# The order of the work behind the attention: other planned durations, and one priority per kind and part of the work

### What is the reference?

```python
x = x + _layernorm(_L0_attn_ref(_layernorm(x), wq, wk, wv, wo))          # 32 heads of 16, rotary, causal
x = x + _layernorm(_L0_ffn_ref(_layernorm(x), gate_w, up_w, down_w, gate_a, gate_b, up_a, up_b, down_a, down_b))
x = x + _layernorm(_L1_attn_ref(_layernorm(x), Win, bin, ...))           # the mixer, below
x = x + _layernorm(_L1_ffn_ref(_layernorm(x), w1, s1, w2, s2, w3, s3))   # weights packed in 4 bits

def _L0_ffn_ref(...):                 # hidden 1376, rank 16; _matmul_lora = x @ w.T + (x @ a.T) @ b.T
    hidden = silu(_matmul_lora(x, gate_w, gate_a, gate_b)) * _matmul_lora(x, up_w, up_a, up_b)
    return _matmul_lora(hidden, down_w, down_a, down_b)

def body(h, p):                       # the mixer: 4 such layers on 64 channels, between Win and Wout
    y = silu(layernorm(h, l1w, l1b))
    y = sconv(y, pr + 1j * pi, lr + 1j * li)      # a recurrence along the sequence
    h = h + y * scl
    y = silu(einsum('blf', layernorm(h, l2w, l2b), w1) + b1_)
    return h + einsum('bld', y, w2) + b2_

def _L1_ffn_ref(...):
    W1, W3, W2 = dequant_q40(w1, s1), dequant_q40(w3, s3), dequant_q40(w2, s2)
    return (silu(x @ W1.T) * (x @ W3.T)) @ W2.T
```

### What was edited?

No instruction is added or taken out. The scheduler gets other durations for many kinds of steps (a few shown below; the default `lag` is 0.07 us in place of 0.15), and `URGENT` has a number for each kind of step and part (block `s` and half `ch`), over 150 keys, where it had 20 for whole parts. The steps split during the attention are the same in both. The numbers are in us of supposed time to the end; they only decide between ready steps that could begin at the same time.

```diff
-        def put(engine, us, *event, after=(), rank=1, lag=0.15):
+        def put(engine, us, *event, after=(), rank=1, lag=0.07):
...
-            put("DVE", 0.78, "x_sum", s, tau, ...
+            put("DVE", 0.95 if s < 2 else 0.75, "x_sum", s, tau, ...
...
-                put("PE", 0.7, "xt", s, tau, ...
+                put("PE", 0.45, "xt", s, tau, ...
...
-                    put("PE", 1.05, "win", tau, ...
+                    put("PE", 0.5, "win", tau, ...
...
-            put("DVE", 1.25, "h_stats", ch, n, k, after=(source,), rank=0)
+            put("DVE", 1.45, "h_stats", ch, n, k, after=(source,), rank=0)
...
-                put("PE", 1.35, "wout", tau, ...
+                put("PE", 0.75, "wout", tau, ...
...
-                    put("PE", 0.4, "merged", m, after=(("side_lo", 2), ("merge", m - 1), ("lora_x", 0)), rank=0)
+                    put("PE", 0.26, "merged", m, after=(("side_lo", 2), ("merge", m - 1), ("lora_x", 0)), rank=0)
...
-                    main(0.235 * len(parts_of(s, part)), "gate_up", s, ch, m, g, part, ...
+                    main(0.2285 * len(parts_of(s, part)), "gate_up", s, ch, m, g, part, ...
...
-                main(0.71, "down", s, ch, gq, j, m, ...
+                main(0.69, "down", s, ch, gq, j, m, ...
...
-        put("ACT", 2.8, "decay", after=(("full", 1, 0, 1),), rank=3)
+        put("ACT", 1.5, "decay", after=(("full", 1, 0, 1),), rank=3)
...
-                put("DVE", 2.2, "turns", l, k, ...
+                put("DVE", 3.1, "turns", l, k, ...
...
-        put("DVE", 3.2, "scales", ...
+        put("DVE", 1.1, "scales", ...
...
-        URGENT = {('boundary', 0, 0): 9, ('boundary', 1, 0): 387, ('boundary', 1, 1): -19, ('boundary', 2, 0): 48, ('boundary', 2, 1): 43, ('boundary', 3, 0): -31,
-                  ('boundary', 3, 1): -139, ('dequant', 0, 0): -9, ('evict', 0, 0): 238, ('ffn', 1, 0): -44, ('ffn', 1, 1): 32, ('ffn', 3, 0): -133,
-                  ('ffn', 3, 1): 43, ('lora', 0, 0): 296, ('mixer', 0, 0): 344, ('mixer', 1, 0): 23, ('weights', 1, 0): -155, ('weights', 1, 1): -54,
-                  ('weights', 3, 0): -86, ('weights', 3, 1): -189}
+        URGENT = {('active', 0): -694, ('active', 1): 1283, ('affine', 0): 230, ('affine', 1): 1653, ('bout_hi',): 136,
...
+                  ('full', 3, 1): -816, ('gate', 0): 650, ('gate', 1): 1212, ('gate_up', 1, 0): 235, ('gate_up', 1, 1): -411,
...
+                  ('lora_xh',): 774, ('merge',): 1087, ('merged',): 1046, ('mixer_in',): 134, ('o_hi',): -340, ('o_lo',): -282,
...
+                  ('w_in', 1, 0): -1015, ('w_in', 1, 1): -893, ('w_in', 3, 0): 657, ('w_in', 3, 1): -517, ('w_lo', 1, 0): -1169,
+                  ('w_lo', 1, 1): -123, ('w_lo', 3, 0): -335, ('w_lo', 3, 1): 586, ('win', 1, 0): 483, ('win', 1, 1): 1198, ('wo',): -439,
...
         def part_of(what, *i):
-            if what in ("q_in", "q_shift", "q_scale", "q_keep"):
-                return "dequant", 0, 0
-            if what in ("w_in", "w_hi", "w_lo"):
-                return "weights", i[0], i[1]
...
+            if what in ("win", "wout"):
+                return what, 1 + (what == "wout"), i[0] // TB
+            if what in ("w_in", "w_hi", "w_lo", "gate_up", "silu", "full", "h_hi", "h_lo", "down"):
+                return what, i[0], i[1]
...
+            return (what,)
```

More of the change, by code:

```diff
@@ L364, in boundary @@
             ch, rank = tau // TB, int(s < 2)
-            put("DVE", 1.0, "y_stats", s, tau, after=(ready,), rank=rank)
+            put("DVE", 1.1, "y_stats", s, tau, after=(ready,), rank=rank)
             put("POOL", 0.9, "y_rstd", s, tau, after=(("y_stats", s, tau),), rank=0)
@@ L369, in boundary @@
                 put("POOL", 0.8, "y_off", tau, after=(("y_rstd", s, tau), ("offsets", ch)), rank=0)
-            put("DVE", 0.78, "x_sum", s, tau, after=(("y_rstd", s, tau),) if s < 3 else (("y_scale", tau), ("y_off", tau)), rank=rank)
+            put("DVE", 0.95 if s < 2 else 0.75, "x_sum", s, tau, after=(("y_rstd", s, tau),) if s < 3 else (("y_scale", tau), ("y_off", tau)), rank=rank)
             if s < 3:
@@ L374, in boundary @@
                 put("ACT", 0.82, "xn", s, tau, after=(("x_rstd", s, tau), xn_free(s, tau), *([("wo", FIRST_WO[-1])] if s == 0 else [])))
-                put("PE", 0.7, "xt", s, tau, after=(("xn", s, tau), *xt_bank_free(s, tau)), rank=0)
+                put("PE", 0.45, "xt", s, tau, after=(("xn", s, tau), *xt_bank_free(s, tau)), rank=0)
                 if s == 1:
                     put("ACT", 0.65, "xt_mix", s, tau, after=(("xt", s, tau), ("win", tau - 2)), rank=0)
-                    put("PE", 1.05, "win", tau, after=(("xt_mix", s, tau), ("merge", NM - 1), ("lora_x", 1), *([("h_zero", ch, 0)] if tau % TB == 2 else [])), rank=0)
+                    put("PE", 0.5, "win", tau, after=(("xt_mix", s, tau), ("merge", NM - 1), ("lora_x", 1), *([("h_zero", ch, 0)] if tau % TB == 2 else [])), rank=0)
                 else:
@@ L386, in norm @@
             source = (("h_zero", ch, k) if n == 0 else ("h_conv", ch, n - 1, k) if n % 2 else ("h_mlp", ch, n - 1, k))
-            put("DVE", 1.25, "h_stats", ch, n, k, after=(source,), rank=0)
+            put("DVE", 1.45, "h_stats", ch, n, k, after=(source,), rank=0)
             put("POOL", 1.15, "h_rstd", ch, n, k, after=(("h_stats", ch, n, k),), rank=0)
             put("ACT", 0.65, "h_norm", ch, n, k, after=(("h_rstd", ch, n, k),), rank=0)
-            put("PE", 0.3, "h_turn", ch, n, k, after=(("h_norm", ch, n, k),), rank=0)
+            put("PE", 0.2, "h_turn", ch, n, k, after=(("h_norm", ch, n, k),), rank=0)
         def mixer(ch):
@@ L399, in mixer @@
                     put("ACT", 0.47, "active", ch, n, k, after=(("h_turn", ch, n, k),), rank=0)
-                    put("DVE", 0.4, "cos_in", ch, n, k, after=(("active", ch, n, k), ("turns", l, 1)), rank=0)
+                    put("DVE", 0.52, "cos_in", ch, n, k, after=(("active", ch, n, k), ("turns", l, 1)), rank=0)
                     put("POOL", 0.6, "sin_in", ch, n, k, after=(("active", ch, n, k), ("turns", l, 1)), rank=0)
@@ L405, in mixer @@
                     put("POOL", 0.6, "cos_out", ch, n, k, after=(("cos_scan", ch, n, k),), rank=0)
-                    put("DVE", 0.45, "sin_out", ch, n, k, after=(("sin_scan", ch, n, k),), rank=0)
-                    put("PE", 0.65, "h_back", ch, n, k, after=(("cos_out", ch, n, k), ("sin_out", ch, n, k), ("scales",)), rank=0)
+                    put("DVE", 0.5, "sin_out", ch, n, k, after=(("sin_scan", ch, n, k),), rank=0)
+                    put("PE", 0.45, "h_back", ch, n, k, after=(("cos_out", ch, n, k), ("sin_out", ch, n, k), ("scales",)), rank=0)
                     put("DVE", 0.28, "h_conv", ch, n, k, after=(("h_back", ch, n, k),), rank=0)
@@ L414, in mixer @@
                     put("DVE", 0.3, "affine", ch, n + 1, k, after=(("h_turn", ch, n + 1, k),), rank=0)
-                    put("PE", 0.7, "up", ch, n + 1, k, after=(("affine", ch, n + 1, k), *up_bank_free(ch, n + 1, k)), rank=0)
+                    put("PE", 0.6, "up", ch, n + 1, k, after=(("affine", ch, n + 1, k), *up_bank_free(ch, n + 1, k)), rank=0)
                     for f in range(2):
                         put("ACT", 0.45, "gate", ch, n + 1, k, f, after=(("up", ch, n + 1, k), *([("gate", ch, n + 1, k, 0)] * f)), rank=0, lag=0.15 * f)
-                    put("PE", 1.0, "h_down", ch, n + 1, k, after=(("gate", ch, n + 1, k, 1),), rank=0)
+                    put("PE", 0.88, "h_down", ch, n + 1, k, after=(("gate", ch, n + 1, k, 1),), rank=0)
                     put("DVE", 0.28, "h_mlp", ch, n + 1, k, after=(("h_down", ch, n + 1, k), ("h_bias", ch, n + 1, k)), rank=0)
@@ L424, in mixer @@
             for tau in range(TB * ch, TB * ch + TB):
-                put("PE", 1.35, "wout", tau, after=(("bout_lo",), ("affine", ch, n, tau % TB // 2), *wout_bank_free(tau)), rank=0)
+                put("PE", 0.75, "wout", tau, after=(("bout_lo",), ("affine", ch, n, tau % TB // 2), *wout_bank_free(tau)), rank=0)
                 boundary(2, tau, ("wout", tau))
@@ L469, in products @@
                     start = [("w_lo", s, ch, m, g), *turned_tiles(s - 1, ch), *free] if part == 0 else []
-                    main(0.235 * len(parts_of(s, part)), "gate_up", s, ch, m, g, part, after=start + [("lora_x", ch)] * (s == 1 and part == 2))
+                    main(0.2285 * len(parts_of(s, part)), "gate_up", s, ch, m, g, part, after=start + [("lora_x", ch)] * (s == 1 and part == 2))
                 if g == 0:
@@ L490, in down @@
                     start.append(before)
-                main(0.71, "down", s, ch, gq, j, m, after=start + [("h_lo", s, ch, m), ("w_lo", s, ch, m, 2)])
+                main(0.69, "down", s, ch, gq, j, m, after=start + [("h_lo", s, ch, m), ("w_lo", s, ch, m, 2)])
                 if (j, m) == [e for e in order if e[0] == j][-1]:
@@ L501, in wo_product @@
             tau = THEN_WO[n]
-            main(2.9, "wo", tau, after=[("o_lo", tau)] + ([("y_wo", THEN_WO[n - 2])] if n >= 2 else []))
```

(25 more changed lines are left out.)

30 lines of the change are left out of this document (28 added, 2 removed).

### What did one profiled run look like?

The page is one execution under the profiler, slowest core; times in us unless marked ns, Lnnn a source line. Parts: engine busy times, 40 slices in busy tenths (PEclk is TensorE's granted clock), DMA queues, the critical chain, the costliest instruction groups (busy, mean ns, idle before and its releaser), DMA issues.

```text
span 765.9 us, 13055 instructions
## 1 busy us (share of the span) xinstructions
PE 725.4 (95%) x4471; PEld 537.7 (70%) x4471; DVE 522.0 (68%) x1138; ACT 396.4 (52%) x698; POOL 465.8 (61%) x677
## 2 busy tenths in 40 slices
PE   8999899999989989989989999999989999999995
PEld 7888455555545677867867877776777777688884
DVE  6986677777757598768658765988976766820115
ACT  5321488888868854534225446435455644543411
POOL 4635434543344336947467867958896885894833
PEclk9999999999989999999999999999999999999998
DMA  9004855566670013756762444535254231242301
GB/s 332 17 1 104 298 173 171 167 192 193 205 283 1 14 43 120 232 166 193 255 188 81 144 130 129 172 103 159 82 158 120 77 91 45 78 149 73 101 1 55
DMA packets 56994, 101.39 MB, mean 132 GB/s; under 512 B 13728, under 2 KB 17312, under 8 KB 55008
## 3 DMA queue, kind: packets, MB, share of 16 engines
q1 hardware_dynamic: 53392, 81.88, 34.8%
q0 software_dynamic: 3072, 18.09, 6.6%
q10 hardware_dynamic: 464, 0.59, 0.3%
HBM read 74.58 MB, written 27.00 MB: 133 GB/s over the span
## 4 chain that ended last, share of the span: by engine, by line
PE 72%; DVE 9%; POOL 7%; ACT 4%; issue 3%; DMA 3%; SPq 1%; DVEq 0%; ACTq 0%; POOLq 0%
PE psum L1718 23%; PE psum L1738 13%; PE psum L1559 7%; PE psum L1838 5%; PE psum L1825 5%; PE psum L1615 4%; PE psum L1529 3%; POOL wgu_lo L888 2%; POOL h_lo L893 2%; PE psum L1769 1%; PE psum L1619 1%; PE psum L1817 1%; PE psum L1761 1%; PE psum L1808 1%; PE psum L1535 1%
## 5 line engine op out<-in xcount | busy, mean ns | idle before, releaser
L1718 PE MATMUL psum<-xt_hi,wgu_hi 128*128 128x512 f32 (+1 forms) x352 | 140.2, 398 | 0.0
L1718 PE MATMUL psum<-xt_hi,wgu_lo 128*128 128x512 f32 (+1 forms) x352 | 138.7, 394 | 0.0
L1718 PE MATMUL psum<-xt_lo,wgu_hi 128*128 128x512 f32 (+1 forms) x352 | 138.1, 392 | 0.0
L888 POOL TENSOR_TENSOR wgu_lo<-raw,wgu_hi 128x512 fp32r<-128x512 f32 (+1 forms) x88 | 117.5, 1339 | 24.9 <-ACT wgu_hi L1068 24.2
L1484 DVE TENSOR_REDUCE negmax<-psum 128x2 f32<-128x512 f32 (+3 forms) x128 | 98.9, 821 | 39.3 <-PE psum L1619 39.0
L938 POOL TENSOR_SCALAR_AFFINE_SELECT probs<-probs 128x256 f32<-128x256 f32 x128 | 52.1, 408 | 98.4 <-ACT probs L1130 97.0
L1130 ACT ACTIVATE probs<-psum 128x1024 f32<-128x1024 f32 (+3 forms) x128 | 87.5, 704 | 23.0 <-PE psum L1825 20.6
L1068 ACT ACTIVATE wgu_hi<-raw 128x512 fp32r<-128x512 f32 (+1 forms) x88 | 54.4, 618 | 68.0 <-PE psum L1718 33.7
L1355 DVE TENSOR_TENSOR hf<-sg,psum 128x512 f32<-128x512 f32 (+1 forms) x44 | 30.0, 683 | 86.4 <-PE psum L1718 59.6
L888 POOL TENSOR_TENSOR wd_lo<-raw,wd_hi 128x512 fp32r<-128x512 f32 (+1 forms) x44 | 61.3, 1400 | 41.6 <-ACT wd_hi L1075 41.6
L1738 PE MATMUL psum<-wd_hi,h_hi 128*128 128x512 f32 (+1 forms) x176 | 73.1, 415 | 5.0 <-POOL h_lo L893 4.5
(11 more groups left out here) (223 smaller groups left out, 1547.1 us busy)
## 6 DMA issues: line engine op xcount, KB each, us to landing
raw<-full SPq DMA_DIRECT2D x60, 256.0 KB, 2.7
raw<-in_gu_t SPq DMA_DIRECT2D x40, 256.0 KB, 3.0
stage_w<-in_w SPq DMA_DIRECT2D x30, 256.0 KB, 3.1
full<-stage_w SPq DMA_DIRECT2D x30, 256.0 KB, 3.1
xt_hi<-turned POOLq DMA_DIRECT2D x7, 1024.0 KB, 5.4
xt_lo<-turned POOLq DMA_DIRECT2D x7, 1024.0 KB, 7.6
turned<-w_hi SPq DMA_DIRECT2D x52, 128.0 KB, 3.3
turned<-w_lo SPq DMA_DIRECT2D x26, 128.0 KB, 2.4
```

The lines of the kernel that those rows point to most:

```text
L888: nc.gpsimd.tensor_tensor(lo, src, hi.bitcast(F32), ALU.subtract).then_inc(sem("w_lo"), 1)
L1718: ins = nc.tensor.matmul(bank[q % 3][0:n, :], (wgu_hi, wgu_lo)[hi_w][:, q % 4, k, 0:n], XT[hi_x][:, k, ch * 512:ch * 512 + 512], start=ite ...
```

### How long did it take before?

| | before |
|---|---|
| median of 3 runs | 773.2 us (773.01 to 778.76) |
| the profiled execution's own time | 767.69 us |
| its span | 765.9 us |
| PE busy | 725.4 us (95% of the span) |
| DVE, ACT, POOL busy | 522.0, 396.4, 465.8 us (68, 52, 61%) |
| PE on the chain that ended last | 72% |
| mean granted TensorE clock | 0.99 of full speed |

### Faster or slower?

The kernel now needs 0.52% more time.

The changed kernel takes 775.8 us (median of 20 runs), the kernel before 771.9 us (median of 20 runs): ratio 1.0052, 95% interval 1.0029 to 1.0074. It is slower by half a per cent. The quickest executions are 773.6 and 768.1 us, 5.5 us apart. A ratio in this text is the one on record with its interval; it can differ by some tenths of a per cent from the quotient of the two medians.

What follows compares the result with a forecast made beforehand. Behind the attention the kernel was taken as bound by TensorE, with 15.7 us idle. Taking away some 6 and 2 us and giving 1.5 back made 773.2 - 6.5 = 766.7 us, range 758 to 775.

Steps and rivals of the forecast that it cites:

- the early waits: From 300 to 430 us, waits for merged low-rank weights and h_lo: some 6 of 9.1 us idle time taken away.
- the later idle time: TensorE's idle time from 430 to 740 us: a better order takes 2 of the 6.6 us away.
- 1.5 us of new waits: Behind the attention, 1.5 us given back where priorities of over a thousand put one kind in front of everything.
- TensorE's busy time stays: From 300 to 740 us, matmuls stay busy for 424.3 of 440 us, as no instruction is added or removed.
- durations nearer to the real ones make a better order: Behind the attention, such a plan places a step when its input is really there; no size of its own.
- The strongest way to the other side: At four or five group ends, late POOL splits or mixer steps add 13 us, 3 us still won: 783 us.

### Why was the prediction wrong?

I forecast 766.7 us, 6.5 us (0.8%) below the 773.2 us of the first three executions, from idle time of TensorE that a better order takes away; measured were 775.8 against 771.9 us, 0.5% slower and outside my range of 758 to 775 us. That the time stays within 1%, to which I gave 0.45, came true with the other sign, as a small gain and two losses added up. Behind the attention the work is four stages: the first feed-forward block on the first and on the second half of the tokens, then the second block on the first and on the second half. The mixer of the first half runs within stage 2, that of the second half within stage 3.

The main cause: at the ends of stages 2 and 3 the changed order lets TensorE run out of work that is ready. It puts more large matmuls (the 512-column ones of the feed-forward products, 396 in a stage) ahead of the mixer's steps, so that 24 in place of 48 are left behind the mixer's last transposition in stage 2 and 36 in place of 48 in stage 3. In stage 2 TensorE then waits for the mixer's last tiles (4.1 us for the normed tokens, 1.3 us for the mixer's normed values). In stage 3 its longest wait, 2.6 us, is for the low part of the last hidden values, which GpSimd makes only behind the norm of the mixer's last tile. Behind these waits TensorE's clock falls to the lower level. From the product that stands 48 large matmuls ahead of the stage's end, the two ends took 27.0 and 23.1 us in place of 16.3 and 16.4 us. That the order of these stages costs the time is shown: stage 2 took 140.6 us in the changed order and 134.5 in the order of before, stage 3 134.2 and 127.5, each time with the first stage changed in both kernels; of the 6.7 us in stage 3 about 2 are an estimate of what the joint of the two orders left behind as low clock. How much each wait has in it was not tried.

**That the change would clear the early waits: right.** I took some 6 us away from the waits for the merged low-rank weights and for the low part of the hidden values. The first stage went from 114.2 to 108.8 us, 5.4 us shorter, and a kernel with the changed order in this stage alone took 765.1 against 770.7 us (ratio 0.9944, interval 0.9912 to 0.9976). That is 5.6 us by the medians and 4.3 us by the ratio, most of the 6.5 us that I forecast for the whole.

**That the later idle time would fall by 2 us: wrong.** This step was the first to fail. I counted the idle time of 6.6 us behind it as something an order can only make smaller, but for 1.5 us of new waits. In stage 2 TensorE's time without work (length less busy) went from 5.1 to 8.5 us and in stage 3 from 3.1 to 4.8 us. Those stages hold a chain of steps, each of which needs the one before it: the mixer. What matters there is what is left to cover its end, and no row that I read showed that. I should have asked the trace for the last 20 us of each of these stages: in the kernel before, TensorE was busy 14.8 of 16.3 us and 16.2 of 16.4 us there, and less than 2 us were to be won.

**That TensorE's busy time stays: wrong.** The instructions are the same, but in the two stages they took 131.3 and 127.5 us in place of 128.7 and 124.3 us, 5.8 us more, since the granted clock in the ends of the two stages was 0.87 and 0.85 in place of 1.00. The sum closes: 5.8 us of busy time and 5.1 us of idle time are lost, 5.4 us are won in the first stage, 5.5 us in all; the quickest executions of the two kernels lie 773.6 - 768.1 = 5.5 us apart.

**That durations nearer to the real ones make a better order: not so with these.** With the new durations and the old priorities the kernel took 795.4 against 770.7 us, ratio 1.033 (1.026 to 1.040); 15 and 9 large matmuls were left behind the mixer's last transposition. With the new priorities on top of these durations the ratio is 1.005. The durations of TensorE's small steps push the mixer back the furthest in the lists (15 left in either half when they alone are new). One such step, in the trace of the kernel before (start us, us, what), and a second one with its reader:

```profile
511.51 1.12 PE L1780 MATMUL psum<-wout,active 64*128 64x512 f32 x2
512.07 0.79 PE L1781 MATMUL psum<-bout,one_rows 64*128 64x512 f32 x1
512.32 0.99 PE L1761 MATMUL psum<-active,w1t 64*128 64x128 f32 x8
...
651.37 1.12 PE L1780 MATMUL psum<-wout,active 64*128 64x512 f32 x2
652.76 0.70 DVE L1294 BATCH_NORM_STATS2 bnst<-psum 128x6 f32<-128x512 f32 x1 [1.46 <-PE psum L1781]
```

The output product begins at 511.51 us, the next step starts at 512.32, and its own end is at 512.07 + 0.79 = 512.86: it holds the queue for 0.81 us and is done after 1.35 us. Its reader, which waited for the second one, began 1.39 us behind that product's start. The old duration was 1.35 us, the new one 0.75. A planner with one number per step and 0.07 us of lag thinks the result ready half a microsecond early. The Trainium skill, in "TensorE: Matmul & The Clock Gate", section "Step-by-step: what each phase is for", says that the drain of one matmul overlaps the fill of the next; the rows agree in so far as the next step starts 0.54 us ahead of this one's end. That this gap is what makes the new durations bad is argued, not shown: the lists with one kind of durations alone did not run, and the shorter durations of the other engines and of the large products move the mixer back as well.

**The strongest way to the other side: nearly what came.** I had named late splits on GpSimd and late mixer steps, with the new priorities as the cause and 13 us of new waits like the one of 2.9 us as the price. One such wait came: in stage 3 the last hidden values' split stands behind a norm of the mixer, TensorE waits 2.6 us for it, and the priorities are -2549 for the split and 1081 for the norm. The price was another: 5.1 us of idle time, and 5.8 us from the falling clock, which I had left out. Which of the two, durations or priorities, makes the mixer late is not settled. The new durations alone make it later than the changed kernel has it; but the list of the old durations with the new priorities, which did not run, leaves only 24 large matmuls in stage 2 as well.

What is still open is where within stage 2 the mixer falls behind. With the last 156 large matmuls of that stage in the order of before, the stage's end was back at 16.3 us, but TensorE stood still for 4.2 us where the two orders were joined, and the stage took 137.6 us, half way between 134.5 and 140.6; a part of that stand is the joint's own. With only its first 72 large matmuls as before the stage took 141.5 us, so that a late entry into the mixer is not the cause. Which steps lose the time in between was not tried, nor was the changed kernel with the one split on GpSimd moved ahead.

### What carries over to other kernels?

When independent products cover a chain of dependent steps, an order that clears TensorE's waits along the way can still lose at the chain's end, if too few products are left for it. Count what is left behind the chain's last step, in each stage, before and after a change of the order: here 48 left went with an end of 16 us, 24 to 36 with 23 to 28 us, and 9 to 15 with 28 to 31 us. The count is a sign and not a price: the short counts also move small steps into the end, and in the second half a wait of 2.6 us for a split that stood late in GpSimd's queue went with the 36. So look at the queues of the other engines there too. It seems worth trying, and was not tried here, to give a planner two numbers for a step, how long it holds the queue and when its reader may begin. And test a new set of planning numbers stage by stage: splicing two orders at a product took the gain of one stage without the losses of the others and gave 765.1 us.

### What did the runs show of the hardware?

A short stand of TensorE costs more than itself. In the changed kernel it worked 0.66 of 4.4 us and then ran 3.4 us at a mean of 0.57; it worked 1.9 of 4.7 us and then ran 6.8 us at 0.53; with 4.2 us of standing still in the spliced kernel, 6.8 us at a mean of 0.74 followed. Behind a wait of 1.4 us at the end of stage 2 in the kernel before the clock stayed at 1.00, but behind two waits of 1.3 and 0.5 us in the changed kernel 3.4 us at 0.58 followed. This is not left to chance alone: no one of the 20 executions of the changed kernel had a mean clock above 0.984, while the kernel before reached 0.991 and the one with only stage 1 changed 0.992.

The clock can also fall where the order has no part in it. The attention is the same in both kernels, and in the profiled execution of the changed one its clock was at the lower level from 81.6 to 102.1 us:

```profile
72.00:81.60 9.60, 7.67 (x46) 5.81 (x44) 4.80 (x10) 1.69 (x3) 7.88 (x12) 0.97 0.66 193
81.60:102.10 20.50, 20.18 (x110) 11.25 (x109) 10.80 (x19) 7.71 (x11) 3.14 (x7) 0.51 0.61 216
```

Here 9.6 us in which TensorE was busy for 7.7 us go ahead of 20.5 us at the lower clock. The kernel before, with 7.8 us busy in the same 9.6 us, kept 1.00. Executions of the kernel before spread from 768 us at a mean clock of 0.991 to 777 us at 0.975, more than the 5.5 us between the two kernels. What decides which clock an execution gets in the attention was not found.
